# Two of every 64 gathered tiles fetched row by row from SyncE and ScalarE in the last two passes of a graph network kernel

## The chip, the cores and the metric

The kernel runs on one core of a Trainium2 chip. The metric is device time in microseconds (us) of one launch. The core has five engines with instruction streams of their own: TensorE (PE in the rows, PEld for its weight loads), VectorE (DVE), ScalarE (ACT), GpSimd (POOL) and SyncE (SP). They meet at semaphores: an instruction may raise one, and an engine may wait until one has reached a value. Each engine takes its instructions strictly in the order in which they stand. SP, ACT and POOL can issue DMAs, which the core's 16 DMA engines carry out; an issue by SP or ACT shows in the rows under SPq or ACTq, with the time that the issuing instruction took and not that of the transfer.

## The reference

Four graph layers follow one another on 6250 nodes of 64 features and 206250 edges, which are sorted by destination. The passes that matter here belong to the last layer, which sums neighbours twice:

```
def _gin_agg(x, src, dst, num_nodes):
    agg = jax.ops.segment_sum(x[src], dst, num_segments=num_nodes)
    return agg + x
x = _gin_agg(x, src, dst, n) @ W1 + b1
x = jax.nn.relu(x)
x = _gin_agg(x, src, dst, n) @ W2 + b2
```

Around it: `x = layernorm(x + layer(x))` for each of the four layers (attention with a softmax per destination, a gated two-layer network with edge features, a clipped-score attention, and this one). Everything is fp32. The second linear map commutes with the sum, so the kernel multiplies by W2 before the second pass and adds the bias after it.

## The kernel before

**Tiling.** The edges are cut into 1612 tiles of 128 edges, one edge a partition, and 8 tiles make a group: 202 groups, the last with 4 tiles. The kernel walks all groups five times. Passes 1 to 3 serve the first three layers, passes 4 and 5 the two sums above. Pass 4 reads `x3_table`, the layer's input, and pass 5 reads `y3_table`, the projected hidden features; both lie in HBM with one 256-byte row a node. (The views print these tables without their digit: `x_table`, `y_table`.)

**What a group of pass 4 or 5 does.** POOL issues one indirect DMA a tile (`gather`, L461 to L476, the DMA itself on L474): 128 rows of the table, named by a column of `src_idx`, land in one tile of the buffer `work`. There are two half buffers of 8 tiles, for even and odd groups. DVE builds the group's one-hot matrices (L1056). TensorE waits until all 8 tiles have landed and multiplies each with its one-hot matrix (`gin_pe`, L965; `reduce`, L731), and DVE adds the 8 results to the running sums in `acc` and `big` at the places of the tiles' first nodes (L1074). Before POOL starts group g it waits until TensorE has reduced group g-2, since that frees the half buffer.

**The other two engines there.** SP stores `x3_table` (L1303), then waits for the whole of pass 4 and the middle stage, stores `y3_table` (L1305), waits for pass 5 and stores the output (L1307, L1308). ACT runs `gin_start_act` (L650: 13 chunks of copies that turn the node features for the sum, ending on L497) while pass 4 starts, then waits for pass 4, runs `gin_act` in the middle stage, and in pass 5 waits for the last layer norm.

**What sets the order around the change.** All streams are written by hand. POOL's gathers are straight code, one instruction a tile; the loops of PE, DVE, ACT and SP are run-time loops with a few rounds written out ahead (`loop_pairs`, `loop_ahead`). A pass starts on POOL when the semaphore `stored` tells that its table has been stored.

**Row addresses from registers.** SP uses them in passes 1 and 3: `load_windows` loads 8 start nodes into 8 registers (L438), and for each makes an address (L440) and issues a DMA of 128 consecutive rows (L441):

```
sp.load(regs, starts[0:1, bass.ds(g * GROUP, GROUP)])
for k in range(GROUP):
    at = sp.snap(regs[k], min_val=0, max_val=N - 1)
    sp.dma_start(window[:, u, k, :], q_table[bass.ds(at, P), :]).then_inc(C["window"][u], 16)
```

The three parts of `work` are `rows` (the gathered tiles), `window` and `product`; passes 4 and 5 use the first alone.

Of the kernel before, what the change touches and what calls it, by code (L numbers as in the profile page):

```python
# [24 lines left out]
P = 128  # L25
GROUP = 8
CHUNK = 4
BIG = 1.0e30
SLOPE = 0.1
EPS = 1.0e-5  # L30
CHAIN2 = 4


def build_gnn(nc, x, src, dst, edge_attr_32, edge_attr_64,
# [18 lines left out]
    GROUPS += GROUPS % 2  # L53
    PAIRS = GROUPS // 2
    EG = GROUP * P
    LAST = GROUPS - 1
    TAIL_TILES = (E - LAST * EG) // P
    TAIL_ROWS = (E - LAST * EG) % P
# [39 lines left out]
    with ctx:  # L98
        def sb(name, shape, dt=f32):
            return ctx.enter_context(nc.sbuf_tensor(name, shape, dt))  # L100
# [49 lines left out]
        score = sb("score", [P, 2, H * GROUP])  # L150
        edge_in = sb("edge_in", [P, 2, GROUP, D])
        edge_t = sb("edge_t", [P, 2, 4, P])
        hidden_t = onehot_t[:].rearrange("p u (c n) e -> p u c n e", c=2)

        big = sb("big", [P, BIGW])
# [12 lines left out]
        def gathers(name):  # L168
            return [sem(f"{name}_gathered{u}") for u in range(2)]
# [55 lines left out]
        G0["gathered"] = gathers("gin_a")  # L225
        G1 = sems("gin_b", "onehot reduced added")
        G1["gathered"] = gathers("gin_b")


        NATW = NAT * P  # L230
# [73 lines left out]
        def loop_pairs(eng, body, peeled=1):  # L304

            for i in range(peeled):
                body(i)
            with eng.Fori(peeled, PAIRS - 1) as i:
                body(i)
            body(PAIRS - 1)  # L310
# [5 lines left out]
        def since(g, n):  # L316

            return not isinstance(g, int) or g >= n
# [134 lines left out]
        def gathered_rows(u, width):  # L453
            return rows[:, u, :, :].rearrange("p k f -> p (k f)")[:, 0:GROUP * width].rearrange("p (k f) -> p k f", k=GROUP)
# [3 lines left out]
                nc.gpsimd.memset(acc[:], 0.0)  # L458
            nc.gpsimd.memset(acc_odd, 0.0).then_inc(zeroed, 1)

        def gather(pool, C, table, width, users):  # L461

            for g in range(GROUPS):
                u = g % 2
                if g >= 2:
                    for s, n in users:
                        if isinstance(s, list):
                            pool.wait_ge(s[u], n * (g // 2))
                        else:
                            pool.wait_ge(s, n * (g - 1))  # L470
                for k in range(GROUP):
                    t = g * GROUP + k
                    if t < TILES:
                        pool.indirect_dma_start(gathered_rows(u, width)[:, k, :], None, table,  # L474
                                                bass.IndirectOffsetOnAxis(src_idx[:, t:t + 1], 0)
                                                ).then_inc(C["gathered"][u], 16)  # L476

        def rows_landed(g, i):

            return landed(i) if not (isinstance(g, int) and g == LAST) else 16 * (GROUP * (i + 1) - (GROUPS * GROUP - TILES))  # L480
# [18 lines left out]
        def square_root(act, n):  # L499

            act.wait_ge(variance, n)
            nc.scalar.activation(stats[:, 1, :], stats[:, 1, :], ACT.Sqrt).then_inc(root, 1)
# [147 lines left out]
        def gin_start_act(act):  # L650

            act.wait_ge(normed, 3)

            def body(i):
                act.wait_ge(M3["xt_ps"], i + 1)
                copy_turned(acc[0:D, bass.ds(i * CP, CP)]).then_inc(M3["xt"], 1)
                if is_chunk(i + 1):
                    stage_nodes(act, M3, i + 1, False)
            stage_nodes(act, M3, 0, True)
            loop_ahead(act, body, 1)  # L660
# [67 lines left out]
        def reduce(C, u, to, width, of):  # L728

            for k in range(GROUP):  # L730
                last = nc.tensor.matmul(to[0:width, k // 4, k % 4 * P:(k % 4 + 1) * P], of(k), onehot[:, u, k, :],  # L731
                                        start=True, stop=True)
            last.then_inc(C["reduced"], 1)
# [230 lines left out]

        def gin_pe(pe, G):  # L965

            def body(i):
                for u in range(2):
                    g = 2 * i + u
                    pe.wait_ge(G["onehot"], g + 1)  # L970
                    pe.wait_ge(G["gathered"][u], rows_landed(g, i))
                    if since(g, 2):
                        pe.wait_ge(G["added"], GROUP * (g - 1))
                    reduce(G, u, bank[u], D, lambda k: gathered_rows(u, D)[:, k, :])
            loop_pairs(pe, body)

        def gin_start_pe(pe):
            def body(i, first):
# [281 lines left out]
        @block.sync  # L1260
        def _(sp):
            sp.wait_ge(filled, 1)
            for nat, v in ((nat_src, src), (nat_dst, dst)):
                for where, part in blocks_of(v):
                    sp.dma_start(nat[where], part).then_inc(graph_in, 16)
            for to, v in first_loads:
                sp.dma_start(to, v).then_inc(nodes_in, 16)
            with sp.Fori(0, NFULL // CHUNK) as i:
                sp.dma_start(nodes[:, tiles(i), :], x[bass.ds(i * CP, CP), :].rearrange("(t p) d -> p t d", p=P)
                             ).then_inc(nodes_in, 16)  # L1270
            sp.dma_start(nodes[0:NREM, NFULL, :], x[NFULL * P:N, :]).then_inc(nodes_in, 16)
            sp.dma_start(part_sums.rearrange("(t p) f -> p t f", p=P), nothing.unsqueeze(1).to_broadcast([P, NODE_TILES, A])
                         ).then_inc(lines_out, 16)
            sp.dma_start(part_line[0:1, 0:P], minus).then_inc(lines_out, 16)
            sp.dma_start(part_line[0:1, P + 2 * NAT * P:2 * P + 2 * NAT * P], minus).then_inc(lines_out, 16)
            sp.wait_ge(graph_cast, 4)
            sp.dma_start(part_line[0, P:P + 2 * NAT * P].rearrange("(c p w) -> p c w", p=P, w=2), part_nodes).then_inc(lines_out, 16)
            sp.dma_start(start_line.rearrange("c p -> p c"), start_i, allow_slow_non_contiguous=True).then_inc(lines_out, 16)
            store_tables(sp, K0, 2)
            sp.wait_ge(lines_out, LINES_OUT)  # L1280
            sp.dma_start(starts[:], start_line.rearrange("c p -> (c p)").rearrange("(a n) -> a n", a=1)).then_inc(starts_in, 16)
            for n in range(2):
                sp.dma_start(nat_parts[:, n, :], part_line[0, P + n:P + n + PART_TILES * P].rearrange("(c e) -> c e", e=P)
                             ).then_inc(starts_in, 16)
            sp.wait_ge(graph_cast, 5)
            sp.dma_start(cut_tiles.rearrange("(c p) e -> p c e", p=P), nat_cuts).then_inc(cuts_out, 16)
            sp.wait_ge(cuts_out, 16)
            for h in range(H):
                sp.dma_start(cut_edges[:, h, :, :], cut_tiles.rearrange("(g k) e -> g k e", k=GROUP)).then_inc(cuts_h, 16)

            sp.wait_ge(starts_in, 48)
            score_regs = [sp.alloc_register(f"sp_start{k}") for k in range(GROUP)]
            sp.wait_ge(K0["table"], 32 * CHUNKS)
            sp.dma_start(part_line_in, part_line[0:1, P - 1:P + PARTS + 1].to_broadcast([P, PARTS + 2])).then_inc(parts_in, 16)
            load_windows(sp, A0, score_regs, None)
            sp.wait_ge(parts_out, 16 * PART_TILES)
            sp.dma_start(node_parts, part_sums.rearrange("(t p) f -> p t f", p=P)).then_inc(parts_back, 16)
            store_tables(sp, K1, 1)
            gated_dma(sp)
            store_tables(sp, K2, 2)  # L1300
            load_windows(sp, C0, score_regs, edge_attr_64)
            sp.wait_ge(normed, 3)
            sp.dma_start(x3_table.rearrange("(t p) d -> p t d", p=P), nodes[:]).then_inc(stored, 16)  # L1303
            sp.wait_ge(M3["proj"], CHUNKS)
            sp.dma_start(y3_table.rearrange("(t p) d -> p t d", p=P), mix).then_inc(stored, 16)  # L1305
            sp.wait_ge(normed, 4)
            sp.dma_start(out[0:NFULL * P, :].rearrange("(t p) d -> p t d", p=P), nodes[:, 0:NFULL, :]).then_inc(stored, 16)  # L1307
            sp.dma_start(out[NFULL * P:N, :], nodes[0:NREM, NFULL, :]).then_inc(stored, 16)  # L1308
            sp.wait_ge(stored, 64)

        @block.gpsimd
        def _(pool):
# [28 lines left out]
            pool.wait_ge(O2["staged"], CHUNKS)  # L1341
            clear_sums(even=False)
            pool.wait_ge(stored, 16)
            gather(pool, G0, x3_table, D, [(G0["reduced"], 1)])
            pool.wait_ge(M3["sum"], CHUNKS)
            clear_sums()
            pool.wait_ge(stored, 32)
            gather(pool, G1, y3_table, D, [(G1["reduced"], 1)])

        @block.scalar  # L1350
        def _(act):
# [33 lines left out]
            attend_act(act)  # L1385
            square_root(act, 4)
            gin_start_act(act)
            gin_act(act)
            square_root(act, 5)

        @block.tensor
# [204 lines left out]
```

## Time and profile before

| | us |
|---|---|
| median of 3 runs | 10985.9 (10985.28 to 10993.83) |
| the profiled execution | 10990.3 |
| its span, first to last instruction | 10988.5 |
| POOL's gathers of pass 4, first to last issue | 6762.2 to 8797.0 |
| POOL's gathers of pass 5, first to last issue | 8884.0 to 10918.7 |
| POOL busy, whole span | 7697.4 (70%) |
| PE / DVE / ACT busy, whole span | 6419.2 / 5022.6 / 1230.7 |

The chain of waits says which engine sets the end: it is read from the last instruction back, at each step to what released it. "Issue" in it is time in which an engine waited for nothing that the profile shows, so POOL's own step from one gather to the next. A stretch table (busy time of each engine between two moments) tells how much room the other engines have there.

### The profile page before, as it was taken

To read this page: it belongs to the slowest core of one execution; us is meant where nothing else is said; L and a number is where in the kernel's file an instruction comes from. 1 tells how busy PE (TensorE), PEld (TensorE's weight loads), DVE (VectorE), ACT (ScalarE), POOL (GpSimd) and SP (SyncE) were. 2 spreads that over 40 slices of the span, in tenths; PEclk is the share of its full clock that TensorE was granted. 3 is DMA by queue.
4 is the path that set the end of the run, shared out by engine and by line. 5 is a ranking of instruction groups with operands and counts; after the bars stand their busy time and mean duration, and the time that the engine had idled before them with its cause. 6 is when DMAs were issued, how large, how long until landed. Compare 5 with 4: busy or idle time off the path is not lost.

```text
span 10988.5 us, 142913 instructions
## 1 busy us (share of the span) xinstructions
PE 6419.2 (58%) x34946; PEld 5514.7 (50%) x34946; DVE 5022.6 (46%) x13040; ACT 1230.7 (11%) x2329; POOL 7697.4 (70%) x8129
## 2 busy tenths in 40 slices
PE   6777877757777777577777774333333343333333
PEld 5766766635555555466666663333333333333332
DVE  4777777633333333466666664333222323333333
ACT  2222222111111111111111111000000000000000
POOL 5777777627777777377777775777777757777775
PEclk6777677758888888688888886555555555555555
DMA  4333333211111111144444441111111111111111
GB/s 106 79 80 80 80 80 79 68 22 39 39 39 39 39 39 39 43 104 103 104 104 104 104 104 45 26 26 26 26 26 26 26 24 26 26 26 26 26 26 25
DMA packets 1232192, 590.60 MB, mean 54 GB/s; under 512 B 1075089, under 2 KB 1102051, under 8 KB 1231972
## 3 DMA queue, kind: packets, MB, share of 16 engines
q0 software_dynamic: 259584, 371.15, 13.4%
q1 hardware_dynamic: 972516, 218.61, 9.4%
q14 instruction: 81, 0.66, 0.0%
q8 instruction: 11, 0.18, 0.0%
HBM read 568.90 MB, written 24.00 MB: 54 GB/s over the span
## 4 chain that ended last, share of the span: by engine, by line
POOL 64%; issue 24%; PE 4%; DVE 3%; DMA 2%; ACT 1%; SPq 0%; DVEq 0%; ACTq 0%; POOLq 0%
POOL work L474 64%; DMA work<-kv_table,src_idx 2%; PE psum L698 1%; PE psum L817 1%; ACT big L543 0%; PE psum L705 0%; PE psum L675 0%; PE psum L752 0%; PE psum L731 0%; DVE psum L1100 0%; DVE big L1102 0%; PE psum L848 0%; PE psum L989 0%; PE psum L998 0%; PE psum L859 0%
## 5 line engine op out<-in xcount | busy, mean ns | idle before, releaser
L474 POOL DMA_INDIRECT work<-kv_table,src_idx x3224 | 3042.4, 944 | 1219.8 <-issue 1008.9
L731 PE MATMUL psum<-onehot,work 128*64 128x128 f32 x6464 | 1459.3, 419 | 2618.0 <-DMA work<-y_table,src_idx 1312.0
L731 PEld LDWEIGHTS psum<-onehot,work 128*64 128x64 f32 x6464 | 1312.5, 225 | 2764.8 <-issue 2762.2
L1074 DVE TENSOR_TENSOR acc<-acc,psum 64x128 f32 (+1 forms) x4040 | 1136.0, 281 | 2973.5 <-PE psum L731 2775.4
L474 POOL DMA_INDIRECT work<-xt_table,src_idx x1612 | 1521.1, 944 | 606.4 <-issue 514.2
L474 POOL DMA_INDIRECT work<-x_table,src_idx x1612 | 1520.8, 943 | 545.2 <-issue 514.1
L474 POOL DMA_INDIRECT work<-y_table,src_idx x1612 | 1520.8, 943 | 522.8 <-issue 514.8
L1056 DVE TENSOR_TENSOR onehot<-psum,dst_rel 128x1024 f32<-128x1024 f32 x1010 | 1227.0, 1215 | 151.7 <-issue 93.3
L1074 DVE TENSOR_TENSOR big<-big,psum 64x128 f32 (+1 forms) x4040 | 1136.2, 281 | 19.2 <-DVE acc L1074 0.9
L705 PE MATMUL psum<-work,onehot_t 128*128 128x64 f32 x6464 | 1009.0, 323 | 160.2 <-ACT onehot_t L638 145.0
L705 PEld LDWEIGHTS psum<-work,onehot_t 128*128 128x128 f32 x6464 | 981.5, 240 | 218.2 <-issue 215.7
L711 PE MATMUL psum<-ident,onehot 128*128 128x128 f32 x3232 | 579.2, 337 | 473.0 <-DVE onehot L1056 463.8
L731 PE MATMUL psum<-onehot,message 128*64 128x128 f32 (+1 forms) x6464 | 827.3, 284 | 3.3 <-DVE big L1074 3.3
L731 PEld LDWEIGHTS psum<-onehot,message 128*64 128x64 f32 (+1 forms) x6464 | 756.2, 146 | 86.3 <-issue 86.2
L711 PEld LDWEIGHTS psum<-ident,onehot 128*128 128x128 f32 x3232 | 455.4, 172 | 584.7 <-DVE onehot L1056 517.5
L752 PE MATMUL psum<-big,message 128*68 128x130 f32 x3232 | 611.4, 367 | 139.0 <-DVE big L1074 131.4
L1197 DVE TENSOR_TENSOR message<-work,psum 128x512 f32<-128x512 f32 x202 | 139.0, 688 | 1195.6 <-DMA work<-xt_table,src_idx 1193.3
L897 PEld LDWEIGHTS psum<-w_2e,onehot_t 128*128 128x128 f32 x3232 | 556.4, 268 | 189.5 <-issue 188.7
L752 PEld LDWEIGHTS psum<-big,message 128*68 128x68 f32 x3232 | 556.0, 199 | 154.1 <-issue 148.9
L897 PE MATMUL psum<-w_2e,onehot_t 128*128 128x128 f32 x3232 | 607.5, 365 | 0.0
L891 PE MATMUL psum<-b_2e,ones 1*128 1x512 f32 x404 | 269.7, 752 | 470.3 <-DVE message L1197 470.2
L1216 DVE TENSOR_TENSOR work<-work,psum 128x512 f32<-128x512 f32 x202 | 139.0, 688 | 703.3 <-DMA work<-kv_table,src_idx 562.5
(198 smaller groups left out, 5454.3 us busy)
## 6 DMA issues: line engine op xcount, KB each, us to landing
work<-q_table SPq DMA_DIRECT2D x3232, 32.0 KB
work<-kv_table,src_idx POOLq DMA_INDIRECT x3224
edge_in<-in_edge_attr_dram SPq DMA_DIRECT2D x201, 256.0 KB
work<-xt_table,src_idx POOLq DMA_INDIRECT x1612
work<-x_table,src_idx POOLq DMA_INDIRECT x1612, 2.4
work<-y_table,src_idx POOLq DMA_INDIRECT x1612, 2.4
edge_in<-in_edge_attr_dram SPq DMA_DIRECT2D x201, 128.0 KB
kv_table<-big SPq DMA_DIRECT2D x26, 256.0 KB, 2.3
```

The lines of the kernel that those rows point to most:

```text
L474: pool.indirect_dma_start(gathered_rows(u, width)[:, k, :], None, table, bass.IndirectOffsetOnAxis(src_idx[:, t:t + 1], 0)).then_inc(C["ga ...
L698: last = nc.tensor.matmul(chunk_w(t), chunk_t[:, t * P:(t + 1) * P], w[:], start=True, stop=True)
L705: last = nc.tensor.matmul(to[:, k * D:(k + 1) * D], onehot_t[:, u, k, :], window[:, u, k, :], start=True, stop=True)
L711: last = nc.tensor.transpose(to[:, k // 4, k % 4 * P:(k % 4 + 1) * P], onehot[:, u, k, :], ident[:])
L731: last = nc.tensor.matmul(to[0:width, k // 4, k % 4 * P:(k % 4 + 1) * P], of(k), onehot[:, u, k, :], start=True, stop=True)
L752: last = nc.tensor.matmul(tile_sums(k)[0:A, :], message[:, u, k, :], coded[:, u, k, :], start=True, stop=True)
L891: nc.tensor.matmul(banks(5), ones[:], b_2e[:].rearrange("a k f -> a (k f)"), start=True, stop=False)
L897: last = nc.tensor.matmul(banks(5)[:, k * D:(k + 2) * D], hidden_t[:, u, c, 2 * j + m, :], w_2e[:, c, :], start=False, stop=c + j + m == 3)
L1056: nc.vector.tensor_tensor(onehot[:, u, :, :], columns.unsqueeze(1).to_broadcast([P, GROUP, P]), dst_rel[:, bass.ds(g * GROUP, GROUP)].unsq ...
L1074: nc.vector.tensor_tensor(to, to, of(k)[0:width, 0:P], ALU.add).then_inc(C["added"], 1)
L1197: nc.vector.tensor_tensor(message[:, u, :, 0:D], gathered_rows(u, D), bank[2][:, 1, :].rearrange("p (k f) -> p k f", k=GROUP), ALU.mult).t ...
L1216: nc.vector.tensor_tensor(product[:, u, :, :], rows[:, u, :, 0:D], qd, ALU.mult).then_inc(C0["chain"], 1)
```

## The change

In passes 4 and 5 the groups are taken in 25 spans of 8, and the last two groups stand alone. In each span the last tile of the group with number 3 (counted from 0) is no longer gathered by POOL but fetched by ACT, and the last tile of group 7 by SP. Each of the two engines loads the tile's 128 source nodes from HBM into one row of SBUF (`line`, one span ahead), loads 8 of them at a time into registers, and issues one DMA of one 256-byte row for each. Two tiles an engine can be under way; the place of a tile is free when the group two spans earlier has been reduced. The rows land in `product` and the nodes' numbers in `window`, both unused in these passes. TensorE waits for the group's 7 tiles of POOL and for 128 row DMAs. Its loop now goes by two spans, with two spans written out ahead of it. The core of the diff:

```diff
+    SPANS = GROUPS // SPAN
+    LEFT = ((SPAN - 1, "sp"), (SPAN // 2 - 1, "act"))
...
+        by_row = product.rearrange("p u k f -> p (u k) f")
...
+        def is_left(g, k):
+
+            return k == GROUP - 1 and g < SPANS * SPAN and g % SPAN in [r for r, _ in LEFT]
...
+        def gather_rows(eng, e, G, table, regs):
+
+            r = [r for r, n in LEFT if n == e][0]
+
+            def line(j, s):
+
+                eng.dma_start(row_index[:, slot_of(e, s), :], src[bass.ds(((j * SPAN + r) * GROUP + GROUP - 1) * P, P)]
+                              .rearrange("(a e) -> a e", a=1)).then_inc(line_in[e], 16)
+
+            def body(i, s, first, last):
+
+                j = 2 * i + s
+                eng.wait_ge(line_in[e], 16 * (j + 1) + lines_before(G))
+                if not first:
+                    eng.wait_ge(G["reduced"], SPAN * (j - 2) + r + 1)
+                if not last:
+                    line(j + 1, 1 - s)
+                for at in range(0, P, GROUP):
+                    eng.load(regs, row_index[:, slot_of(e, s), at:at + GROUP])
+                    for n in range(GROUP):
+                        row = eng.snap(regs[n], min_val=0, max_val=N - 1)
+                        eng.dma_start(by_row[at + n:at + n + 1, slot_of(e, s), :], table[bass.ds(row, 1), :]
+                                      ).then_inc(rows_in[e][s], 16)
+            line(0, 0)
+            body(0, 0, True, False)
+            body(0, 1, True, False)
+            with eng.Fori(1, SPANS // 2) as i:
+                body(i, 0, False, False)
+                body(i, 1, False, False)
+            body(SPANS // 2, 0, False, True)
...
-                    if t < TILES:
+                    if t < TILES and not (left and is_left(g, k)):
...
+            def group(g, u, landed_now, e=None, s=0, i=0):
+
+                pe.wait_ge(G["onehot"], g + 1)
+                pe.wait_ge(G["gathered"][u], landed_now)
+                if e:
+                    pe.wait_ge(rows_in[e][s], 16 * P * (i + 1) + rows_before(G, s))
+                if since(g, 2):
+                    pe.wait_ge(G["added"], GROUP * (g - 1))
+                reduce(G, u, bank[u], D, rows_of(u, e, s))
...
             sp.dma_start(x3_table.rearrange("(t p) d -> p t d", p=P), nodes[:]).then_inc(stored, 16)
+            sp.wait_ge(stored, 16)
+            gather_rows(sp, "sp", G0, x3_table, score_regs)
             sp.wait_ge(M3["proj"], CHUNKS)
...
             gin_start_act(act)
+            row_regs = [act.alloc_register(f"act_row{k}") for k in range(GROUP)]
+            act.wait_ge(stored, 16)
+            gather_rows(act, "act", G0, x3_table, row_regs)
             gin_act(act)
+            act.wait_ge(stored, 32)
+            gather_rows(act, "act", G1, y3_table, row_regs)
```

SP, around the store of the two tables, before. DMA is an issue, 128x64 its shape (partitions by elements), ISA the register work ahead of an issue:

```order
L441 DMA work<-q_table 128x64
L440 ISA
L441 DMA work<-q_table 128x64
L1303 DMA x_table<-nodes 128x52x64
L1305 DMA y_table<-big 128x52x64
L1307 DMA out_dram<-nodes 128x48x64
L1308 DMA out_dram<-nodes 106x64
```

SP now, from the store of the first table on; the loads of the nodes' numbers (L491) and the rows (L503 to L506) are new:

```order
L1382 DMA x_table<-nodes 128x52x64
L491 DMA work<-in_src_dram 1x128 x2
L503 TENSOR_LOAD work
L505 ISA
L506 DMA work<-x_table 1x64
```

The last two rows stand 8 times behind each of 16 register loads for a tile, so that 128 one-row issues a span come between the store of `x3_table` and that of `y3_table`, and as many behind the latter.

ACT, from the end of `gin_start_act` to the middle stage, before:

```order
L332 REGISTER_ALU
L332 COMPARE_AND_BRANCH
L496 COPY acc<-psum 64x2x128
L497 COPY acc<-psum 64x2x128
L667 ACTIVATE big<-psum,b_g 128x512
L669 COPY big<-psum 128x256
```

ACT now, at the same place (the copies have the new line numbers L551 and L552):

```order
L348 COMPARE_AND_BRANCH
L551 COPY acc<-psum 64x2x128
L552 COPY acc<-psum 64x2x128
L491 DMA work<-in_src_dram 1x128 x2
L503 TENSOR_LOAD work
L505 ISA
L506 DMA work<-x_table 1x64
```

The row fetches of pass 4 stand behind the 13 chunks of copies and ahead of the middle stage.

PE, the first groups of pass 4, before (in brackets the semaphores that an instruction waits for):

```order
L731 MATMUL psum<-onehot,work 64x128 [waits gin_a_gathered0,gin_a_onehot]
L731 MATMUL psum<-onehot,work 64x128 x7
L731 MATMUL psum<-onehot,work 64x128 [waits gin_a_gathered1,gin_a_onehot]
L731 MATMUL psum<-onehot,work 64x128 x7
L308 UNCONDITIONAL_BRANCH
```

PE now, groups 1 to 3:

```order
L786 MATMUL psum<-onehot,work 64x128 [waits gin_a_gathered1,gin_a_onehot]
L786 MATMUL psum<-onehot,work 64x128 x7
L786 MATMUL psum<-onehot,work 64x128 [waits gin_a_added,gin_a_gathered0,gin_a_onehot]
L786 MATMUL psum<-onehot,work 64x128 x7
L786 MATMUL psum<-onehot,work 64x128 [waits gin_rows_act0,gin_a_added,gin_a_gathered1,gin_a_onehot]
```

Group 3 is the first that waits for rows (`gin_rows_act0`), ahead of all its 8 matmuls.

## Rows read from the trace of the kernel before

**Rows 1.** The page: chain of waits by engine, and POOL's groups of passes 4, 5

```profile
POOL 64%; issue 24%; PE 4%; DVE 3%; DMA 2%; ACT 1%; SPq 0%; DVEq 0%; ACTq 0%; POOLq 0%
...
L474 POOL DMA_INDIRECT work<-x_table,src_idx x1612 | 1520.8, 943 | 545.2 <-issue 514.1
L474 POOL DMA_INDIRECT work<-y_table,src_idx x1612 | 1520.8, 943 | 522.8 <-issue 514.8
```

**Rows 2.** Line L474: duration ns min/median/max, first and last start us; landing

```profile
L474 POOL DMA_INDIRECT work<-x_table,src_idx x1612: 938/944/961, 6762.2 to 8797.0; - x180
L474 POOL DMA_INDIRECT work<-y_table,src_idx x1612: 938/944/961, 8884.0 to 10918.7; - x180
...
DMA to landing us min/median/max: 2.3/2.4/3.4
```

**Rows 3.** Stretches: passes 4, 5, 1, 3, with busy time of each engine

```profile
core 0: us, PE busy (x) PEld busy (x) DVE busy (x) ACT busy (x) POOL busy (x), PEclk, DMA share, GB/s
6762.10:8799.00 2036.90, 731.43 (x3232) 655.06 (x3232) 610.46 (x1802) 8.48 (x25) 1520.84 (x1612) 0.59 0.12 26
8884.00:10922.00 2038.00, 727.47 (x3218) 654.40 (x3219) 615.51 (x1809) 0.00 (x0) 1520.81 (x1612) 0.58 0.12 26
...
110.00:2161.00 2051.00, 1579.91 (x8842) 1423.58 (x8843) 1502.09 (x3995) 423.75 (x809) 1521.30 (x1612) 0.73 0.32 82
4634.00:6675.00 2041.00, 1454.47 (x10439) 1349.18 (x10440) 1225.54 (x3001) 348.15 (x604) 1521.13 (x1612) 0.88 0.42 104
```

**Rows 4.** SP's own waits in total, times, longest

```profile
SPq L1305 <- ACT big L669: 2121.5, 1, 2121.5
SPq L1307 <- DVE nodes L1019: 2103.6, 1, 2103.6
```

**Rows 5.** Timeline of POOL in pass 5: start, duration, line, idle before

```profile
9022.57 0.94 POOL L474 DMA_INDIRECT work<-y_table,src_idx  x1 [0.30 <-issue]
9023.82 0.94 POOL L474 DMA_INDIRECT work<-y_table,src_idx  x1 [0.31 <-issue]
9026.82 0.94 POOL L474 DMA_INDIRECT work<-y_table,src_idx  x1 [2.06 <-issue]
```

**Rows 6.** Timeline of SP's issues at the start of pass 3

```profile
4640.60 4.39 SPq L441 DMA_DIRECT2D work<-q_table  x8
4645.03 0.43 SPq L401 DMA_DIRECT2D edge_in<-in_edge_attr_dram  x1
4646.24 4.00 SPq L441 DMA_DIRECT2D work<-q_table  x8
...
4676.91 4.36 SPq L441 DMA_DIRECT2D work<-q_table  x8
```

**Rows 7.** Lines L438, L440 and L441: duration ns min/median/max, first and last start

```profile
L438 SPq TENSOR_LOAD <-starts x404: 521/525/733, 118.2 to 6660.1; - x135
...
L440 SPq FUSED_REGOPS  x3232: 44/44/55, 118.9 to 6664.6; - x191
...
L441 SPq DMA_DIRECT2D work<-q_table x3232: 332/333/2387, 119.1 to 6664.7; - x191
```

**Rows 8.** Issues of a single row: L1265 (third of each three), L1274 and L1275

```profile
L1265 SPq DMA_DIRECT2D acc<-in_src_dram x3: 233/442/785, 10.5 to 11.8; - x3
L1265 SPq DMA_DIRECT2D acc<-in_dst_dram x3: 249/399/2083, 12.1 to 14.7; - x3
...
29.45 8.24 SPq L1274 DMA_DIRECT2D part_line<-onehot_t  x1
37.73 0.25 SPq L1275 DMA_DIRECT2D part_line<-onehot_t  x1
```

**Rows 9.** Timeline where pass 4 starts: ACT's last copy, POOL's first and 40th gather

```profile
6777.13 0.37 ACT L497 COPY acc<-psum 64x256 f32<-64x256 f32 x1
...
6762.15 0.95 POOL L474 DMA_INDIRECT work<-x_table,src_idx  x1 [30.19 <-DMA x_table<-nodes]
...
6811.44 0.94 POOL L474 DMA_INDIRECT work<-x_table,src_idx  x1 [0.30 <-issue]
```

**Rows 10.** Timeline where pass 5 starts: POOL's first and 40th gather

```profile
8884.01 0.95 POOL L474 DMA_INDIRECT work<-y_table,src_idx  x1 [8.01 <-DMA y_table<-big]
...
8932.69 0.94 POOL L474 DMA_INDIRECT work<-y_table,src_idx  x1 [0.30 <-issue]
```

**Rows 11.** Timeline of TensorE: one group's reduction

```profile
8915.17 3.67 PE L731 MATMUL psum<-onehot,work 128*64 128x128 f32 x16 [6.31 <-DMA work<-y_table,src_idx]
```

More of the change, by code:

```diff
@@ L29 @@
 SLOPE = 0.1
+SPAN = 8
 EPS = 1.0e-5
@@ L55, in build_gnn @@
     EG = GROUP * P
+    SPANS = GROUPS // SPAN
+    LEFT = ((SPAN - 1, "sp"), (SPAN // 2 - 1, "act"))
+    assert SPANS % 2 == 1 and SPANS * SPAN == GROUPS - 2
     LAST = GROUPS - 1
@@ L227, in build_gnn, with rows_before, lines_before @@
         G1["gathered"] = gathers("gin_b")
+        rows_in = {e: [sem(f"gin_rows_{e}{s}") for s in range(2)] for _, e in LEFT}
+        line_in = {e: sem(f"gin_line_{e}") for _, e in LEFT}
+        def rows_before(G, s):
+            return 0 if G is G0 else 16 * P * ((SPANS + 1 - s) // 2)
+        def lines_before(G):
+            return 0 if G is G0 else 16 * SPANS
         NATW = NAT * P
@@ L459, in clear_sums, with slot_of, gather @@
             nc.gpsimd.memset(acc_odd, 0.0).then_inc(zeroed, 1)
-        def gather(pool, C, table, width, users):
+        def is_left(g, k):
+            return k == GROUP - 1 and g < SPANS * SPAN and g % SPAN in [r for r, _ in LEFT]
+        def slot_of(e, s):
+            return 2 * [n for _, n in LEFT].index(e) + s
+        def gather_rows(eng, e, G, table, regs):
[23 more added lines that the diff above has]
+            body(SPANS // 2, 0, False, True)
+        def gather(pool, C, table, width, users, left=False):
             for g in range(GROUPS):
@@ L965, in gin_pe, with rows_of, span @@
         def gin_pe(pe, G):
[L967 to L975, printed above, removed]
+            by_pool = [GROUP * (r // 2 + 1) - sum(n <= r for n, _ in LEFT) for r in range(1, SPAN, 2)]
+            assert all(r % 2 == 1 for r, _ in LEFT)
+            def rows_of(u, e, s):
+                return lambda k: by_row[:, slot_of(e, s), :] if e and k == GROUP - 1 else gathered_rows(u, D)[:, k, :]
+            def group(g, u, landed_now, e=None, s=0, i=0):
[6 more added lines that the diff above has]
+                reduce(G, u, bank[u], D, rows_of(u, e, s))
+            def span(i, s):
+                j = 2 * i + s
+                for r in range(SPAN):
+                    if r % 2 == 0:
+                        group(SPAN * j + r, 0, 16 * GROUP * (SPAN // 2 * j + r // 2 + 1))
+                    else:
+                        group(SPAN * j + r, 1, 16 * (by_pool[-1] * j + by_pool[r // 2]), dict(LEFT).get(r), s, i)
+            span(0, 0)
+            span(0, 1)
+            with pe.Fori(1, SPANS // 2) as i:
+                span(i, 0)
+                span(i, 1)
+            span(SPANS // 2, 0)
+            group(LAST - 1, 0, 16 * GROUP * PAIRS)
+            group(LAST, 1, 16 * (by_pool[-1] * SPANS + GROUP - (GROUPS * GROUP - TILES)))
         def gin_start_pe(pe):
@@ L1303, in _ @@
             sp.dma_start(x3_table.rearrange("(t p) d -> p t d", p=P), nodes[:]).then_inc(stored, 16)
+            sp.wait_ge(stored, 16)
+            gather_rows(sp, "sp", G0, x3_table, score_regs)
             sp.wait_ge(M3["proj"], CHUNKS)
             sp.dma_start(y3_table.rearrange("(t p) d -> p t d", p=P), mix).then_inc(stored, 16)
+            sp.wait_ge(stored, 32)
+            gather_rows(sp, "sp", G1, y3_table, score_regs)
             sp.wait_ge(normed, 4)
@@ L1343, in _ @@
             pool.wait_ge(stored, 16)
-            gather(pool, G0, x3_table, D, [(G0["reduced"], 1)])
+            gather(pool, G0, x3_table, D, [(G0["reduced"], 1)], True)
             pool.wait_ge(M3["sum"], CHUNKS)
@@ L1347, in _ @@
             pool.wait_ge(stored, 32)
-            gather(pool, G1, y3_table, D, [(G1["reduced"], 1)])
+            gather(pool, G1, y3_table, D, [(G1["reduced"], 1)], True)
         @block.scalar
```

1 line of the change is left out of this document (added).

## Prediction

> **What bounds the kernel now.** First the chain of waits [rows 1]: POOL's gathers are 64% of it and "issue", POOL's step from one to the next, another 24%. Then the line of the gather [rows 2]: in pass 4 its 1612 instructions start between 6762.2 and 8797.0, which is 2034.8 / 1611 = 1.263 us each, and pass 5 gives the same. The stretch table [rows 3] shows that nothing else is near a limit there: of 2037 us TensorE is busy 731, DVE 610, ACT 8, and the DMA engines 12%. SP only waits, 2121.5 and 2103.6 us [rows 4]. So passes 4 and 5 last as long as POOL issues, and a gather taken from POOL is worth 1.263 us as long as nobody else is late. The same pace of POOL in passes 1 and 3, where SP issues 8 large DMAs a group and DMA is busy 32% and 42%, says that DMAs from another queue don't slow it [rows 3].
>
> **What is taken away.** 25 spans with two tiles each, 50 gathers a pass, 100 in all: 100 x 1.263 = 126.3 us off POOL. A span then holds 62 gathers, 62 x 1.263 = 78.3 us. That is the time in which each of SP and ACT must fetch its one tile; I call what they need T.
>
> **What a tile of 128 row DMAs costs.** The nearest rows are SP's own in pass 3: a load of 8 registers and 8 issues with a register address. From the end of the edge DMA at 4645.46 to the end of the eighth issue at 4650.24 are 4.78 us [rows 6]. The eight take 4.00, their issues 0.333 each [rows 7], so one follows another after (4.00 - 0.333) / 7 = 0.524: 0.333 for the issue and 0.191 for register work and the steps between. The load's share is 4.78 - 8 x 0.524 = 0.59. But those issues carry 128 rows. Issues of a single row are in the trace too, without a register address: 0.233, 0.249 and 0.25 us [rows 8]. I take 0.24, since the form is the same and an address from a register has its price in the 0.191 already. A row is then 0.191 + 0.24 = 0.431, eight rows with their load 0.59 + 8 x 0.431 = 4.04, a tile 16 x 4.04 = 64.6. The load of the next tile's node numbers is one more issue with two waits, 0.6.
>
> A rule of the Trainium skill speaks against the 0.24. "DMA: Bandwidth & Descriptors", section on why a DMA increments its semaphore by 16, says that a DMA on k of the 16 engines leaves the other 16 - k increments to the issuing sequencer, which writes them itself, and that a one-element shape has k = 1. By it a one-row issue has 15 writes more than one of 128 rows, and would be expected at 0.333 or above. The single-row issues of rows 8, which raise their semaphores by 16 as well, were shorter, not longer; the trace does not bear the extra price out. By the rule the sum would be that of the second rival below.
>
> The fetches are long straight code, which POOL shows to have a price: every 112 gathers (14 times a pass) one comes 3.00 instead of 1.25 us after the one before [rows 5]. Between two such pauses POOL runs 126 instructions, 112 gathers and 14 waits. A tile of rows is about 408 instructions (address, move and issue 128 times, 16 loads, the rest), 3.2 such stretches: between 0 and 3.2 x 1.75 = 5.6 us. SP's own straight code shows shorter pauses, two of the groups of eight took 4.39 and 4.36 instead of 4.00 [rows 6]; I take 3.2 x 0.37 = 1.2. So **T = 64.6 + 0.6 + 1.2 = 66.4 us**, with 65.2 and 70.8 as its ends. For ACT no row shows an issue; I take SP's price and leave 0.05 us a row more, 6.4 us a tile, for the range. T stays under 78.3, so in the long run both engines wait for POOL, up to two tiles ahead, and their price is hidden.
>
> **What is not hidden: the first tile of each pass.** ACT's tile belongs to group 3, TensorE takes groups in order, and POOL may not start group 5 before group 3 is reduced. Nothing of the tile can be fetched before the table is stored, and in pass 4 ACT is still copying until 6777.5 [rows 9]. From there: node numbers land 2.4 us later (the landing time of rows 2), T, the last row's landing 2.4, the reduction 3.6 [rows 11]: 6785.9 + T. POOL has by then issued groups 0 to 4, 39 gathers, and would go on at 6811.4, where its 40th stood [rows 9]. It waits T - 25.5 = 40.9 us. In pass 5 ACT is free: 8884.0 + 2.4 + T + 2.4 + 3.6 = 8892.4 + T against 8932.7 [rows 10], T - 40.3 = 26.1 us. POOL is the bound, so these stalls are never made good. SP's first tile starts at 6762.2 and 8884.0 and is due with group 7, about 88 us of gathers later plus ACT's stall: it is in time. ACT's second tile is ready T after the first, and POOL has 62 gathers, 78.3 us, before it needs group 11: in time too.
>
> **The sum.** -126.3 + (T - 25.5) + (T - 40.3) = 2T - 192.1, at T = 66.4 **-59.3 us**. The profiled execution took 10990.3 us (span 10988.5 and 1.8 around it): 10931.0. It lies 4.4 above the median of the three runs, so the forecast is **10926.6, say 10927**. With T from 65.2 to 72.8 it is 10924 to 10940. TensorE's new waits, its longer loop and the new semaphores cost nothing that shows: it idles two thirds of these passes [rows 3]; a group of 7 gathers still takes POOL 8.8 us, more than landing and reduction together (2.4 + 3.6). Above T = 78.3 the sum turns: each us is paid in 48 further spans. It crosses zero at T = 79.0, which is 0.53 us a row.
>
> **Rivals.**
>
> *Rows are cheaper than I think.* If the register work overlaps the issue, a row could cost 0.24 plus the 0.04 between two plain issues (29.45 + 8.24 to 37.73 [rows 8]): T = 16 x (0.59 + 8 x 0.28) + 1.8 = 47, net -98, 10888. Against it: 0.191 was there in 3232 issues. The stalls at the start can't fall much further.
>
> *A one-row issue costs what one of 128 rows does.* T = 16 x 4.78 + 1.8 = 78.3, net -35.5, 10950. With pauses like POOL's, 4.4 us more, T is 82.7 and the net 2 x 82.7 - 192.1 + 48 x 4.4 = +184. For it: the only issues with a register address have this price.
>
> *The two queues get in each other's way, and it is slower.* Nothing in the trace shows SP and ACT issuing at once, and all those issues go the way to the same 16 DMA engines. An issue can be held: L1274 took 8.24 us behind a large store [rows 8]. If each issue waits on average for half of the other queue's 0.24, a row costs 0.551, T = 16 x (0.59 + 8 x 0.551) + 1.8 = 81.8, net 2 x 81.8 - 192.1 + 48 x 3.5 = +139.5, 11125. It decides from 0.53 us a row on, 0.10 above my price. Against it: if issues only take turns, two of 0.24 fit into 0.431 with a little shift, and one row of 256 bytes is far less to move than the 128 that SP issued every 0.524 without being held. The Trainium skill, "Perfetto Trace Analysis", section on the hardware path's DMA instruction, has the issuing engines share one descriptor generator, locked for the time of an issue, and the wait for the lock counts in the issue's duration; no run here shows it yet, and by it the price is that of this rival at most.
>
> *Rows wait for each other's landing,* so the change doesn't free anything: 128 x 2.4 = 307 us a tile, 25 tiles a pass, over 11000 us more. SP's eight issues in 4.00 us speak against it.
>
> **Chances.** Forecast (T 64 to 73) 0.57; cheaper rows 0.06; the 128-row price 0.14, of which 0.08 faster and 0.06 within the bound; queues in each other's way 0.22; landing by landing 0.01. A measurement of this kernel can tell about 0.2%, 22 us, from no change. Faster by more 0.57 + 0.06 + 0.08 = 0.71; within 0.06; slower 0.22 + 0.01 = 0.23. The range that holds 8 in 10 runs from 10900 (most of the cheaper rows left out, 0.04) to 11045 (T = 80.2, where 0.15 of the slower cases lie above).
>
> **What would show it.** Right: POOL's gathers x1562 a pass at 1.26 us; one wait on TensorE near 41 us at the start of pass 4 and one near 26 in pass 5, and none later; row issues of 0.24 on SP and ACT about 0.43 apart; SP and ACT waiting for TensorE from the third tile on. Wrong: a wait of POOL for TensorE that returns in every span, with issues of 0.33 or more (second rival), or issues that are short when one queue is alone and longer when both are at work (third). What would overturn the sum most is ACT's price of an issue, for which there is no row at all.

## Result and profile after

| | us |
|---|---|
| before, median in this comparison | 10986.6 (10985.3 to 10993.8) |
| after, median of 4 | 10883.4 (10881.9 to 10902.5) |
| ratio, with 95% interval | 0.9909 (0.9892 to 0.9926) |
| the profiled execution of after, and its span | 10902.5, 10900.7 |
| forecast | 10927 (10900 to 11045) |

The change makes the kernel 103 us faster. The forecast had the sign and not the size, -59, and the time lies below its range. The profiled execution is the slowest of its four; it started pass 4 12.3 us later than before's did (6774.5 against 6762.2), in passes that the change does not touch. So the two are compared here pass by pass.

The page of after, the chain of waits and POOL's groups of passes 4 and 5, answers [rows 1]:

```profile
POOL 62%; issue 24%; PE 5%; DVE 3%; DMA 2%; ACT 1%; ACTq 1%; DVEq 0%; SPq 0%; POOLq 0%
...
L529 POOL DMA_INDIRECT work<-x_table,src_idx x1562 | 1477.5, 946 | 546.4 <-issue 475.7
L529 POOL DMA_INDIRECT work<-y_table,src_idx x1562 | 1477.4, 946 | 508.7 <-issue 476.0
```

POOL is still the bound. Its idle time put down to "issue" fell from 514.1 and 514.8 to 475.7 and 476.0 us, by 38 a pass. Fifty gathers, each with 0.30 of it, account for 15 of the 38; the other 23 have to be explained.

The gather's line, first and last start (the gather is L529 now), answers [rows 2]:

```profile
L529 POOL DMA_INDIRECT work<-x_table,src_idx x1562: 942/947/962, 6774.5 to 8767.3; - x196
L529 POOL DMA_INDIRECT work<-y_table,src_idx x1562: 943/947/962, 8853.0 to 10830.1; - x196
```

From first to last gather pass 4 takes 1992.8 instead of 2034.8 us, 42.0 less (the prediction's sum had 22.3), and pass 5 1977.1 instead of 2034.7, 57.6 less (37.1). About 20 us a pass are missing from the forecast. Two stretches of POOL's timeline show what it did right: the stalls at the start of each pass (start, duration, then idle time ahead and what ended it).

```profile
6822.68 0.95 POOL L529 DMA_INDIRECT work<-x_table,src_idx  x1 [0.30 <-issue]
6863.18 0.95 POOL L529 DMA_INDIRECT work<-x_table,src_idx  x1 [39.55 <-PE psum L786]
...
8900.54 0.95 POOL L529 DMA_INDIRECT work<-y_table,src_idx  x1 [0.30 <-issue]
8926.11 0.95 POOL L529 DMA_INDIRECT work<-y_table,src_idx  x1 [24.62 <-PE psum L786]
```

Both come after the 39th gather, as foretold. Start to start they are 40.49 and 25.57, that is 39.2 and 24.3 longer than a plain step of 1.25; 40.9 and 26.1 were forecast. There is no third one. A stretch further on shows what the prediction did not have: gathers 112 to 114 of pass 5, where [rows 5] has a step of 3.00 us between the last two.

```profile
9016.18 0.95 POOL L529 DMA_INDIRECT work<-y_table,src_idx  x1 [0.30 <-issue]
9017.44 0.94 POOL L529 DMA_INDIRECT work<-y_table,src_idx  x1 [0.30 <-issue]
9018.68 0.95 POOL L529 DMA_INDIRECT work<-y_table,src_idx  x1 [0.30 <-issue]
```

After the stall no step of passes 4 and 5 is longer than 1.28 us: the 14 long steps a pass are gone, all of them, while passes 1 to 3 of the same execution keep theirs behind gathers 113, 225, 337 and so on.

The new work of SP and ACT, durations in ns (min/median/max), first and last start; L506 is the row's issue, L503 the load of 8 registers:

```profile
L506 SPq DMA_DIRECT2D work<-x_table x3200: 224/225/274, 6776.7 to 8671.3; - x189
L506 ACTq DMA_DIRECT2D work<-x_table x3200: 213/214/534, 6791.9 to 8631.0; - x189
...
L503 SPq TENSOR_LOAD <-work x800: 685/782/988, 6775.8 to 10730.1; - x160
L503 ACTq TENSOR_LOAD <-work x800: 722/827/1053, 6790.9 to 10690.2; - x160
```

And whole tiles of 128 rows in the timeline (start, time from the first issue to the end of the last), ACT's first tile and its third to fifth among them:

```profile
7829.19 66.95 SPq L506 DMA_DIRECT2D work<-x_table  x128
...
6791.95 66.11 ACTq L506 DMA_DIRECT2D work<-x_table  x128
...
6927.02 66.01 ACTq L506 DMA_DIRECT2D work<-x_table  x128
...
6994.66 66.16 ACTq L506 DMA_DIRECT2D work<-x_table  x128
...
7065.04 65.71 ACTq L506 DMA_DIRECT2D work<-x_table  x128
...
7867.90 66.42 ACTq L506 DMA_DIRECT2D work<-x_table  x128
```

A one-row issue with a register address takes 0.225 us on SP and 0.214 on ACT, against 0.333 for 128 rows [rows 7]. The 128 rows of a tile take SP 67 us and ACT 66. From one tile's first row to the next one's, where nobody waits, are 68.5 and 67.6 us, and about 2.7 more at every second tile, where the loop starts its next round (ACT's third to fifth tile show both). So a tile needs about 70 us, which is under the 77.4 of a span (62 x 1.249), and SP's wait for TensorE ahead of its next tile has taken the place of [rows 4] (total, times, longest).

```profile
SPq L491 <- PE psum L786: 275.8, 37, 9.7
```

### The profile page after: what moved, and what is told of

It is laid out like the page before. It is cut to its first block, busy times and chain, and to the rows that moved or that the text cites. A ratio compares the mean times of both kernels' runs of the same rounds, so it can differ in the third digit from the quotient of the medians.

```text
span 10900.7 us, 183023 instructions
## 1 busy us (share of the span) xinstructions
PE 6416.7 (59%) x34946; PEld 5516.5 (51%) x34946; DVE 5023.0 (46%) x13040; ACT 1225.0 (11%) x2329; POOL 7621.3 (70%) x8029
## 4 chain that ended last, share of the span: by engine, by line
POOL 62%; issue 24%; PE 5%; DVE 3%; DMA 2%; ACT 1%; ACTq 1%; DVEq 0%; SPq 0%; POOLq 0%
POOL work L529 62%; DMA work<-kv_table,src_idx 2%; PE psum L786 1%; ACTq L506 1%; PE psum L753 1%; PE psum L872 1%; ACT big L598 0%; PE psum L730 0%; PE psum L760 0%; DVE psum L1179 0%; DVE big L1181 0%; PE psum L807 0%; ACTq L503 0%; PE psum L903 0%; PE psum L1068 0%
## 5 line engine op out<-in xcount | busy, mean ns | idle before, releaser
L529 POOL DMA_INDIRECT work<-kv_table,src_idx x3224 | 3049.5, 946 | 1221.5 <-issue 1010.0
L529 POOL DMA_INDIRECT work<-xt_table,src_idx x1612 | 1524.6, 946 | 606.6 <-issue 514.5
L529 POOL DMA_INDIRECT work<-x_table,src_idx x1562 | 1477.5, 946 | 546.4 <-issue 475.7
L529 POOL DMA_INDIRECT work<-y_table,src_idx x1562 | 1477.4, 946 | 508.7 <-issue 476.0
```

## Experiments

In the trace of the kernel before, the 14 long steps of pass 4 and the 14 of pass 5 take 2.88 to 3.00 us where the others take 1.25. That is about 1.7 us each, 23.4 and 23.8 a pass, 47 in both. Three readings of why they went away stood against each other. **Group of 7**: POOL's count of gathers no longer fits something that fits with 8 a group. **Rows beside**: the row DMAs of the other queues do it. **Idle**: the long stall at the start of the pass does it, once for the whole pass.

### ACT's and SP's tile later in the span

```diff
-    LEFT = ((SPAN - 1, "sp"), (SPAN // 2 - 1, "act"))
+    LEFT = ((SPAN - 1, "act"), (SPAN - 3, "sp"))
```

> The changed kernel with the two tiles later in the span: SP's in group 5, ACT's in group 7 (groups 7 and 3 before). All say that the first waits shrink: in pass 4 SP's first tile is reduced about 74.5 us after the pass starts, POOL needs it after 55 gathers (69 us), so POOL waits 5 to 6 us a pass in place of 39 and 24. Theory 'idle': POOL's pauses of 1.7 us every 112 gathers stayed away in passes 4 and 5 because POOL had once stood still for 24 to 40 us in the pass; then they come back here, 13 or 14 a pass, and the time is about 10876. Theory 'group of 7': they stayed away because groups of 7 gathers shift the count of 112 against the group starts; then they stay away, 10830. Theory 'rows beside': they stay away because SP and ACT issue one-row DMAs all the time; also 10830.

Measured: 10832.0 against 10992.7, ratio 0.9856 (0.9839 to 0.9872). POOL's stalls now come after 55 gathers; this is the one of pass 4:

```profile
6831.13 0.94 POOL L529 DMA_INDIRECT work<-x_table,src_idx  x1 [0.30 <-issue]
6837.53 0.94 POOL L529 DMA_INDIRECT work<-x_table,src_idx  x1 [5.47 <-PE psum L786]
```

They cost 5.2 and 6.0 us, and passes 4 and 5 have no long step. The sum is 100 x 1.249 + 47 - 11.2 = 160.7 less, and 160.7 is measured. So the stall is indeed what the first tile's place makes it, and a stall of 40 us is not needed for the long steps to go. Rows beside and a short idle stay possible.

### The rows not fetched at all

SP and ACT fetch nothing and TensorE waits for nothing; it multiplies whatever lies in the two tiles' places.

```diff
-            gather_rows(sp, "sp", G0, x3_table, score_regs)
...
-                if e:
-                    pe.wait_ge(rows_in[e][s], 16 * P * (i + 1) + rows_before(G, s))
```

> The changed kernel without the row fetches: SP and ACT issue nothing in passes 4 and 5, the two tiles a span are left out (TensorE takes stale rows for them). No stall at the start, 50 gathers a pass fewer. Theory 'group of 7': no pauses of POOL in passes 4 and 5, 10883 - 63 = 10820. Theories 'idle' and 'rows beside': pauses are back (13 or 14 a pass of 1.7 us), 10866.

Measured: 10821.7, ratio 0.9845 (0.9826 to 0.9865). The stretch table of the two passes (length, then busy us and instructions of each engine) shows POOL at one gather each 1.249 us from end to end (1562 gathers in 1950 us):

```profile
6764.80:8715.10 1950.30, 730.96 (x3232) 654.87 (x3232) 610.64 (x1802) 8.52 (x25) 1473.74 (x1562) 0.59 0.14 26
8801.30:10751.00 1949.70, 727.65 (x3216) 654.83 (x3216) 614.09 (x1801) 0.00 (x0) 1473.76 (x1562) 0.58 0.14 26
```

There is no stall, no row beside and no long step: 100 x 1.249 + 47 = 171.9 less, 171.0 is measured. Rows beside and idle both fall: the long steps go without either.

### The rows fetched beside all 1612 gathers

POOL gathers everything, SP and ACT fetch the two tiles a span as well, and nobody reads what they fetch.

```diff
         def is_left(g, k):
-            return k == GROUP - 1 and g < SPANS * SPAN and g % SPAN in [r for r, _ in LEFT]
+            return False
...
```

> POOL gathers all tiles as in the kernel before, and SP and ACT fetch the two tiles a span row by row beside it, unread (TensorE checks that they have landed one span later, so nobody stalls). The cost of the row traffic to everybody else alone. Theory 'rows beside': POOL's pauses vanish in passes 4 and 5, 10986 - 47 = 10940. Theories 'idle' and 'group of 7': pauses as before, 10987. If the row traffic slows POOL, above that.

Measured: 10996.1, ratio 1.0002 (0.9992 to 1.0013).

```profile
L529 POOL DMA_INDIRECT work<-x_table,src_idx x1612: 940/944/961, 6764.6 to 8800.7; - x180
L529 POOL DMA_INDIRECT work<-y_table,src_idx x1612: 938/944/961, 8888.1 to 10923.8; - x180
```

2036.1 and 2035.7 us from first to last, as before (2034.8 and 2034.7), with 14 long steps in each pass. The 12,800 row DMAs cost POOL nothing and spare it nothing.

### Rows in the first span alone

Only groups 3 and 7 of each pass lose a tile; all later groups are POOL's.

```diff
-            return k == GROUP - 1 and g < SPANS * SPAN and g % SPAN in [r for r, _ in LEFT]
+            return k == GROUP - 1 and g in [r for r, _ in LEFT]
...
```

> Only the first span of passes 4 and 5 has its two tiles fetched row by row (4 gathers fewer in all), all others are gathered by POOL; so the stall at the start is there, and after it neither groups of 7 nor row traffic. Theory 'idle': stalls of 39 and 24 us, no pauses behind them: 10986 + 63 - 5 - 47 = 10997. Theories 'group of 7' and 'rows beside': stalls, and pauses every 112 gathers: 11044.

Measured: 11047.6, ratio 1.0050 (1.0034 to 1.0066). POOL's timeline of pass 5, first around gather 111 (group 14), then around gather 223 (group 28); the gather is L524 here:

```profile
9076.88 0.95 POOL L524 DMA_INDIRECT work<-y_table,src_idx  x1 [0.30 <-issue]
9078.14 0.94 POOL L524 DMA_INDIRECT work<-y_table,src_idx  x1 [0.30 <-issue]
9079.38 0.94 POOL L524 DMA_INDIRECT work<-y_table,src_idx  x1 [0.30 <-issue]
...
9217.92 0.94 POOL L524 DMA_INDIRECT work<-y_table,src_idx  x1 [0.30 <-issue]
9220.92 0.95 POOL L524 DMA_INDIRECT work<-y_table,src_idx  x1 [2.06 <-issue]
```

The stalls are there (39.93 and 25.46 start to start). After the 14 groups that hold 110 gathers there is no long step, nor is any up to gather 222; from group 28 on there is one every 14 groups again. A gain from the idle would have lasted; it lasted for one block of 14 groups. The sum, 62.9 of stalls less 4 x 1.249 and 2 x 1.7, is +54.5, and +54.8 is measured: the stalls' price stands too.

### SP's tile alone

```diff
-    LEFT = ((SPAN - 1, "sp"), (SPAN // 2 - 1, "act"))
+    LEFT = ((SPAN - 1, "sp"),)
```

ACT fetches nothing.

> One part of the change alone: SP fetches its tile (group 7 of each span), ACT none, so POOL has 63 gathers a span and 1587 a pass. By the reading that blocks with a missing gather lose POOL's long steps altogether: no step of 3 us in passes 4 and 5, no stall at the start of either (the tile is due only with group 7), 50 x 1.249 + 28 x 1.75 = 111 us less, 10880. If one missing gather in 64 is not enough and the long steps stay: 50 x 1.263 = 63 us less, 10928. By the rival of the two queues in each other's way, SP alone would be quicker a row than the 0.415 us beside ACT (0.38 or less); if the queues don't touch each other it stays at 0.415 and a tile at 67 us.

Measured: 10901.9 against 11007.3, ratio 0.9902 (0.9886 to 0.9919), 105.4 less, as much as the whole change. Neither pass stalls at its start. In each pass four steps of about 1.75 us are left, 0.5 longer than the others, behind gathers 113, 554, 995 and 1436; here is the first of pass 5:

```profile
8987.39 0.95 POOL L529 DMA_INDIRECT work<-y_table,src_idx  x1 [0.30 <-issue]
8989.15 0.95 POOL L529 DMA_INDIRECT work<-y_table,src_idx  x1 [0.82 <-issue]
```

The four follow the only blocks of 14 groups with 111 gathers (one tile missing); the others hold 110 and have no long step. 50 x 1.249 + 47 - 8 x 0.5 = 105.5. Two of SP's tiles in the middle of pass 4:

```profile
7808.50 66.89 SPq L506 DMA_DIRECT2D work<-x_table  x128
7887.19 67.14 SPq L506 DMA_DIRECT2D work<-x_table  x128
```

SP's tiles take 66.9 and 67.1 us with ACT idle, as they did beside ACT (66.95): ACT's queue does not slow SP's. (No run has ACT fetching alone.) It also says what ACT's half of the change is worth as it stands: 50 gathers, 62.5 us, and the 4 us of these eight steps, less 63.5 of stalls, about nothing.

### POOL's waits put elsewhere, and one POOL instruction more

Two kernels that keep all 1612 gathers. The first moves or repeats POOL's wait for a free half buffer; the second adds POOL instructions to a block.

```diff
+                    if k in wait_at(g):
+                        free(g)
+                    if k == GROUP - 1 and -1 in wait_at(g + 1):
+                        free(g + 1)
...
```

> The kernel before, with POOL's waits for a free half buffer put elsewhere, another way in each pass, all 1612 gathers kept: pass 1 as it was (a wait on the first gather of a group); pass 2 the same wait again on the fifth gather; pass 3 on every gather; pass 4 one gather earlier, on the last gather of the group before; pass 5 one earlier for odd groups only, so that 7 and 9 gathers stand between two waits by turns. Question: is the long step of POOL after gathers 112, 224, ... (about 3.0 in place of 1.25 us, 14 a pass) tied to the gather that carries the wait, or to the count of gathers? If to the wait, it moves to 111, 223, ... in pass 4 and goes or moves in pass 5; if to the count, it stands at 112k in all five passes and the time is that of before, 10990 within 10. If uneven groups alone are what takes it away, pass 5 has none and the time is 10966.

Measured: 10987.8, a single run, against 11007.3 for the kernel before beside it, of which no trace was taken. The 20 us say nothing of the waits: passes 4 and 5 have the length that they have in the trace of the kernel before, which took 10990.3 (2037.1 and 2035.4 us here, 2034.8 and 2034.7 there). Where the 20 us come from is not shown; POOL's plain step differs a little from execution to execution (1.2483 us here, 1.2500 in the run with SP's tile alone, from the same comparison), and that much over 8060 gathers is 14 us. The long steps stand behind gathers 113, 225, ... in all five passes, wherever the wait is; passes 4 and 5 (L480 here):

```profile
L480 POOL DMA_INDIRECT work<-x_table,src_idx x1612: 938/944/961, 6756.7 to 8793.8; - x180
L480 POOL DMA_INDIRECT work<-y_table,src_idx x1612: 938/944/961, 8880.1 to 10915.4; - x180
```

Where the waits stand, and how many there are, has no part in it.

```diff
+                    if extra == "gather" and t % 112 == 55:
+                        pool.indirect_dma_start(product[:, t // 112 // 8, t // 112 % 8, :], None, table,
+                                                bass.IndirectOffsetOnAxis(src_idx[:, t:t + 1], 0)).then_inc(spare, 16)
...
```

> The kernel before with one more POOL instruction once every 14 groups or once a group, all 1612 gathers kept: pass 1 as it was; pass 2 a memset of one element ahead of group 14k's first gather; pass 3 one ahead of each group; pass 4 a spare gather into unused columns ahead of tile 112k + 55; pass 5 a memset between the first and the second gather of group 14k. Question: does POOL's long step of 3 us depend on how many gathers POOL has issued, or on anything that breaks the row of 112 equal steps? If on the count of gathers, passes 2, 3 and 5 keep 14 long steps and pass 4 has them shifted against the groups or none, as in the kernel with two tiles fewer in the first span alone (none at group 14, the next at group 28). If a break of the row is enough, passes 2, 3 and 5 have none and gain 24 us less the memsets. If on nothing of this, all five keep 14 and the time is that of before plus 14 x 1.25 = 17 us and the memsets.

Measured: 10988.0 against 10994.6, a single run of each. Passes 2, 3 and 5 keep all 14 long steps; a memset of 0.09 us goes into the gap between two gathers. Pass 4, with 14 gathers more, has none (L486 are the kernel's own gathers, L483 the spare ones):

```profile
L486 POOL DMA_INDIRECT work<-x_table,src_idx x1612: 940/944/961, 6764.7 to 8793.8; - x180
L486 POOL DMA_INDIRECT work<-y_table,src_idx x1612: 938/944/961, 8880.1 to 10915.6; - x180
...
L483 POOL DMA_INDIRECT work<-x_table,src_idx x14: 940/944/947, 6834.1 to 8667.7; - x14
```

POOL's timeline in pass 4 at gathers 113 and 114:

```profile
6905.18 0.94 POOL L486 DMA_INDIRECT work<-x_table,src_idx  x1 [0.30 <-issue]
6906.43 0.94 POOL L486 DMA_INDIRECT work<-x_table,src_idx  x1 [0.30 <-issue]
```

1626 gathers take 2029.1 us, 1612 take 2035.5 in pass 5. A plain count of POOL's gathers would bring a long step somewhere in pass 4 too, so that is not it. In every pass of every run here the long steps go with the number of gathers in a block of 14 groups: 112 cost 1.7 us more, 111 about 0.5, and 108 to 110 or 113 nothing.

### A version that beats both

The version with the later tiles, and in passes 1 to 3 one spare gather every 14 groups, beside the same version without spares.

```diff
+                    if not left and t % 112 == 55:
+                        if spares:
+                            pool.wait_ge(spare, 16 * len(spares))
+                        pool.indirect_dma_start(unread[:, 0:width], None, table,
+                                                bass.IndirectOffsetOnAxis(src_idx[:, t:t + 1], 0)).then_inc(spare, 16)
+                        spares.append(t)
...
```

> Both kernels to be beaten: the version with SP's tile in group 5 and ACT's in group 7 of each span, and in passes 1 to 3 one spare gather every 14 groups into a buffer that nobody reads. By what the run with spare gathers in pass 4 alone gave (a block of 14 groups with 113 gathers has no long step): none of the 14 long steps in passes 1 to 3 either, 14 x 1.75 = 24.5 saved and 14 x 1.249 = 17.5 spent, 7 us a pass, 21 us in all against the same version without spares. If the long steps of passes 1 to 3 are another thing than those of 4 and 5, they stay and it is 3 x 17.5 = 52 us slower than the version without spares.

> The version with SP's tile in group 5 and ACT's in group 7 once more, beside the one with spare gathers: 0.9856 of the kernel before, as it was measured first, within 0.0015.

Measured on one chip: 10809.8 with spares, ratio 0.9830 (0.9817 to 0.9844), and 10836.6 without, ratio 0.9854 (0.9838 to 0.9869). POOL's groups in the version with spares (busy, mean ns, then idle time and what ended it):

```profile
L538 POOL DMA_INDIRECT work<-xt_table,src_idx x1612 | 1521.0, 944 | 583.0 <-issue 491.0 <-DMA xt_table<-big 92.0
...
L534 POOL DMA_INDIRECT unread<-xt_table,src_idx x14 | 13.2, 943 | 4.3 <-issue 4.3
```

No block of 14 groups in passes 1 to 3 is followed by a long step any more (pass 1 keeps some waits in its first 32 gathers): "issue" in pass 2 is 491.0 for 1612 gathers, 0.305 each. The long steps of these passes go by the same number, and more gathers make the passes shorter: 26.8 us in all, 21 expected.

## Why the prediction had the direction and not the size

**The step that failed: "a gather taken from POOL is worth 1.263 us".** That is a mean over 1611 steps, of which 1597 are about 1.248 and 14 are 2.9 to 3.0. Taking 50 gathers away was priced as 50 means, so the long steps were to shrink by one in 32. They went altogether: 50 x 1.249 + 23.6 = 86.1 us a pass in place of 63.2. The difference, 2 x 22.9 = 45.8, is the error; with it the sum becomes -105, and -103 is measured. (In the profiled execution of after the two passes are 99.6 us shorter. There a gather takes 947 ns where before's takes 944, in all five passes, and the plain step is 1.251; over 3100 steps that is 8 us given back. The later tiles' run, with as many gathers, has 944 again, so this belongs to that execution and not to the change.)

**Long straight code, and 126 instructions between two pauses.** The prediction read the long steps as a price of POOL's instructions, "112 gathers and 14 waits". The waits are no instructions of their own in passes 4 and 5 (the gather itself carries them); in pass 1 they are, and its long steps stand behind the same gathers. Moving or repeating them changes nothing, and a memset in every group changes nothing. Only gathers count. Nor is it the loading of code. Between 9000 and 9060 us of the kernel before, around the long step of [rows 5], the DMA table of that window names the gathers' queue alone and not the queue that it calls "instruction":

```profile
q0 software_dynamic: 1500, 1.54, 11.3%
```

Over passes 4 and 5 that queue moves a packet about every 160 us, while the long steps come every 141.5; some lie 4 us from the nearest packet and others nearly 80. What laps after 14 groups, and why 112 gathers meet it, no run here tells; it stays open.

**T = 66.4 us** was right within 1.5, by errors that cancel. From landing of the node numbers to the last row's issue the first tile of ACT took 1.05 (register load) + 66.11 = 67.2. A row costs less than the 0.431 put down for it (0.38 on ACT, 0.415 on SP from one issue to the next). The load of 8 registers costs more: the instruction takes 0.782 us on SP and 0.827 on ACT, where [rows 7] had 0.525, and with the slower first row behind it the load's share is about 0.84 and 1.09 where 0.59 stood. SP's own short pauses came as put down: a step in some 41 is 0.73 and not 0.42 us, three a tile. The end of a loop's round, 2.7 us at every second tile, was not in T at all; it cost nothing, since T stayed under the span.

**The stalls**, forecast at 40.9 and 26.1, hold within 2 us, and no later span stalls. That is closer than the terms deserve: with the measured 67.2 for T they would be 41.7 and 26.9. The ends beside T were put down too long: POOL's next gather follows 5.1 us after the last row's issue and not 6.0, and the node numbers are there about 1.2 us sooner. That SP and ACT wait for TensorE from the third tile on is wrong: SP does so from the sixth tile of pass 4 and the seventh of pass 5, ACT from the eleventh of both, since a tile of about 70 us leaves them 7 us of each span and not the 12 of the forecast. **ACT's price of an issue**, for which there was no row, is the lower of the two.

**The 128-row price** is out: 0.214 and 0.225 stand against 0.333. The rule of the Trainium skill that the prediction set beside it ("DMA: Bandwidth & Descriptors", section on why a DMA increments its semaphore by 16), which leaves most increments of a one-element transfer to the issuing sequencer, would have let one expect more time a row; the trace shows less. (A row's data is a single packet here: between 7800 and 7900 us of after, ACT's queue moved 346 packets for 174 issues, two each, one of 256 and one of 4 bytes for a row.)

**Queues in each other's way** is out: a tile of SP takes the same with and without ACT, and POOL's passes are the same with and without 12,800 row DMAs beside them. The lock on a shared descriptor generator that the Trainium skill tells of ("Perfetto Trace Analysis", section on the hardware path's DMA instruction) leaves no mark here: of 3200 issues SP's median and maximum beside ACT are 225 and 274 ns, and 225 and 274 without.

**Landing by landing** is out with the 0.4 us a row. **Cheaper rows** named 10888 and came nearest by number, but for a reason that did not hold: T was not 47.

## What to carry to other kernels

A mean step hides its parts: look at the spread of the steps before pricing a removed one, since an edit may take away the rare long steps or leave them all, and neither is the mean. When work is handed to a slower engine, the first piece sets a stall that the bound never makes good; give that engine the piece that is due last. Test each half of such a change alone: here one half paid for all, and the other only for its own stall.

## What the runs showed of the hardware

- POOL's indirect gathers of 128 rows follow each other at 1.249 us, but here a block of 14 groups with exactly 112 of them costs about 1.7 us more and one with 111 about 0.5; 108 to 110 and 113 cost nothing. One more gather a block made a pass 6 us shorter. The cause is open.
- A one-row DMA with a register address takes 0.225 us to issue on SP and 0.214 on ACT, at 0.415 and 0.38 from one to the next; the first behind a register load on ACT takes about 0.45.
- Loading 8 registers took 0.525 us from the row of start nodes [rows 7] and 0.782 (SP) and 0.827 (ACT) from a row of the large buffer `work`.
- With SP and ACT both issuing a row each 0.4 us, SP kept the pace that it has alone, and POOL's gathers kept theirs.
- Where a loop on SP or ACT of two tiles (256 row issues) starts its next round, 4.4 to 4.8 us lie between two row issues in place of 1.8 to 2.0 between other tiles.
